# Sandwich layer in fp32: second item's tiles shifted by one column group, masks used a slot later, e computed from PSUM on VectorE

**Trace summary.** How to read it: one execution, slowest core, us unless ns; L and a number is a source line. 1 busy time by engine, 2 the same in 40 slices (tenths; PEclk the granted TensorE clock), 3 DMA queues, 4 the chain that set the end, 5 groups by cost and what they waited for, 6 DMA issues and landing times.

```text
span 219.1 us, 8117 instructions; the slowest of 8 cores (215.1 to 219.1 us)
## 1 busy us (share of the span) xinstructions
PE 186.7 (85%) x3600; PEld 163.0 (74%) x3600; DVE 112.6 (51%) x331; ACT 84.8 (39%) x163; POOL 100.2 (46%) x149
## 2 busy tenths in 40 slices
PE   7675899999999996998998987999998599759880
PEld 2465688889897785886887976999996497648770
DVE  3457338729559572514563404334765334584663
ACT  3241554554432426072524264523222604228520
POOL 1049547765663616524654055745452452930011
PEclk9998899999999997699999999999999859999998
DMA  5999200000000000000000000000000000000001
GB/s 116 237 285 274 87 4 6 3 3 3 4 4 3 3 3 0 3 3 3 0 3 4 3 3 3 3 3 3 3 3 27 0 3 0 0 3 27 0 25 28
DMA packets 5972, 6.52 MB, mean 30 GB/s; under 512 B 560, under 2 KB 4016, under 8 KB 5936
## 3 DMA queue, kind: packets, MB, share of 16 engines
q1 hardware_dynamic: 5936, 5.98, 10.2%
HBM read 5.45 MB, written 0.52 MB: 27 GB/s over the span
## 4 chain that ended last, share of the span: by engine, by line
PE 54%; DVE 18%; issue 8%; ACT 7%; POOL 6%; DMA 3%; SPq 1%; POOLq 0%; DVEq 0%; ACTq 0%
PE ps L327 8%; PE ps L328 8%; PE ps L420 6%; PE ps L372 5%; PE ps L359 4%; PE ps L410 4%; PE ps L347 4%; PE ps L326 4%; PE ps L475 4%; DMA kkv<-w_qk 3%; DVE wt L775 3%; DVE pm L772 3%; PE ps L392 3%; ACT L602 2%; DVE qs L728 2%
## 5 line engine op out<-in xcount | busy, mean ns | idle before, releaser
L772 DVE TENSOR_TENSOR pm<-ps,table 128x512 f32<-128x512 f32 x32 | 20.6, 684 | 24.1 <-PE ps L420 23.3
L635 ACT ACTIVATE pds<-ps 128x512 f32<-128x512 f32 x16 | 9.6, 598 | 55.3 <-PE ps L372 55.3
L837 POOL TENSOR_TENSOR pds<-pds,table 128x256 f32<-128x256 f32 x16 | 11.7, 731 | 42.1 <-ACT pds L635 42.1
L826 POOL TENSOR_TENSOR root<-ve,minus_half 128x2 f32<-128x2 f32 (+1 forms) x18 | 11.9, 665 | 29.4 <-DVE ve L687 26.9
L775 DVE TENSOR_TENSOR wt<-ps,table 128x512 f32<-128x512 f32 x32 | 20.5, 680 | 3.4 <-PE ps L420 3.4
L372 PE MATMUL ps<-pm,kkv 128*32 128x128 f32 x512 | 17.8, 277 | 5.1 <-DVE pm L772 2.9
L372 PEld LDWEIGHTS ps<-pm,kkv 128*32 128x32 f32 x512 | 12.7, 109 | 9.2 <-issue 3.5
L327 PE MATMUL ps<-hid_lo,wh_hi 128*128 128x256 f32 x64 | 16.8, 300 | 1.0 <-DVE qs L728 0.5
L728 DVE TENSOR_TENSOR qs<-ps,table 128x256 f32<-128x256 f32 x16 | 6.7, 423 | 21.4 <-ACT kt L581 21.4
L327 PE MATMUL ps<-gel_lo,wh_hi 128*128 128x256 f32 x64 | 16.2, 292 | 1.7 <-DVE gel_lo L759 1.0
L737 DVE SCALAR_TENSOR_TENSOR pre<-ps,scale,silu 128x256 f32<-128x256 f32 x16 | 7.4, 482 | 18.7 <-ACT silu L602 18.7
(11 more groups left out here) (124 smaller groups left out, 525.8 us busy)
## 6 DMA issues: line engine op xcount, KB each, us to landing
kkv<-w_qk SPq DMA_DIRECT2D x2, 256.0 KB, 5.6
kkv<-w_kv SPq DMA_DIRECT2D x2, 256.0 KB, 6.6
gel<-w SPq DMA_DIRECT2D x2, 256.0 KB, 8.9
pre<-h SPq DMA_DIRECT2D x2, 256.0 KB, 8.9
ring<-h SPq DMA_DIRECT2D x2, 256.0 KB, 8.0
x<-h SPq DMA_DIRECT2D x2, 256.0 KB, 8.4
out<-outt SPq DMA_DIRECT2D x4, 128.0 KB, 1.9
table<-tables SPq DMA_DIRECT2D x1, 384.0 KB, 8.3
```

Source lines behind the costliest of these rows:

```text
L635: fn(pds[:, p % 2].rearrange("p i k t -> p (i k t)"), x_v, ACT.Copy).then_inc(s_pdc, 1)
L772: tt(pm[:, i], a_v[:, i], lower, ALU.mult).then_inc(s_m, 1)
L826: tt(root[:, i, cs], ve[:, i, cs], minus_half[:, cs], ALU.pow).then_inc(s_root[name], 1)
L837: tt(p_part, p_part, gain[:, c * P:(c + 1) * P].unsqueeze(1).to_broadcast([P, 2, P]), ALU.mult).then_inc(s_pg, 1)
```

**Starting point.**

| what | value |
|---|---|
| time, median of 3 runs | 221.52 us (221.11 to 225.9) |
| the profiled execution's own time | 220.94 us |
| span of its slowest core | 219.1 us |
| spans of the 8 cores | 215.1 to 219.1 us |
| granted TensorE clock of that core | 0.958 |
| busy: PE / PEld / DVE / ACT / POOL | 186.7 / 163.0 / 112.6 / 84.8 / 100.2 us |

**Task.**

```python
def step(carry, qkv):                      # per token
    C_prev = GAMMA * C_QV                  # GAMMA = 0.99
    k_C = einsum('bhk,bhkv->bhv', k_t, C_prev)
    G = GAMMA * G + k_t[..., :, None] * k_C[..., None, :]
    S_K = GAMMA * S_K + k_t[..., :, None] * k_t[..., None, :]
    C_QV = C_prev + q_t[..., :, None] * v_t[..., None, :]
    S_C = einsum('bhij,bhjv->bhiv', S_K, C_QV)
    o_t = einsum('bhk,bhkv->bhv', q_t, S_C - G)

def ffn(x):
    h = silu(tlin(x, w1)) * tlin(x, w2)    # 128 -> 512
    h = gelu(tlin(h, h1))                  # 512 -> 512, exact gelu
    h = gelu(tlin(h, h2))
    return tlin(h, w3)                     # 512 -> 128

x = x + layernorm(attention(layernorm(x)) @ Wo)
x = x + layernorm(ffn(layernorm(x)))
```

**Change tried.** The pipeline of a pair is one slot deeper. In slot s TensorE first makes the scores of pair s and the weights of pair s-2; then the state products, the mask products of pair s-1 and the outputs of pair s-3; then the fills. VectorE masks scores and weights at the start of the slot, and the results are used in the next one. The items' products lie in one PSUM bank each (banks 6 and 7, columns: P, D, S updates, outputs, E updates). The tiles of item 1 are one column group on from those of item 0, and the loops go over items inside parts; so the outputs of item 1 come out two heads on, for which the rows of Wo are turned on the host and its q is copied by two DMAs into a turned tile qr. VectorE makes e with two operations straight from PSUM, and ScalarE's one copy of all products (768 columns where all are there) waits for e. The high halves of the hidden tiles go from GpSimd to ScalarE. The fills are in a new order, alternate between banks 0 and 1, and in slots 18 to 24 have banks of their own; layernorms are split in two steps, with slots of their own.

```diff
+    put(-2, "xt.0.0")
+    put(-1, "qk.0.0", "qk.0.1")
+    put(0, "kv.0.0", "qk.0.2", "kv.0.1", "qk.0.3")
+    put(1, "kv.0.2", "kv.0.3")
+    put(2, "xt.1.0", "turn.0.0", "qk.1.0", "kv.1.0")
+    put(3, "qk.1.1", "turn.1.0", "kv.1.1", "qk.1.2")
+    put(4, "qk.1.3", "turn.2.0", "kv.1.2", "kv.1.3", "xt.2.0")
+    put(5, "qk.2.0", "turn.3.0", "kv.2.0")
+    put(6, "qk.2.1", "turn.4.0", "kv.2.1", "wo.0.0")
+    put(7, "qk.2.2", "turn.5.0", "kv.2.2")
+    put(8, "qk.2.3", "kv.2.3", "xt.3.0")
+    put(9, "xt2.0.0", "qk.3.0", "kv.3.0", "gu.0.0", "gu.0.1", "gu.0.2", "gu.0.3")
+    put(10, "qk.3.1", "turn.8.0", "kv.3.1", "h1.0.0", "wo.1.0")
+    put(11, "qk.3.2", "turn.9.0", "kv.3.2", "h1.0.1")
+    put(12, "qk.3.3", "turn.10.0", "kv.3.3", "h2.0.0")
+    put(13, "xt2.1.0", "turn.11.0", "h2.0.1", "gu.1.0", "gu.1.1", "gu.1.2", "gu.1.3")
+    put(14, "turn.12.0", "h1.1.0", "wo.2.0")
+    put(15, "turn.13.0", "h1.1.1", "w3.0.0")
+    put(16, "xt2.2.0", "h2.1.0", "h2.1.1")
+    put(17, "gu.2.0", "gu.2.1", "gu.2.2", "gu.2.3", "wo.3.0")
+    put(18, "w3.1.0", "wo.3.1")
+    put(19, "h1.2.0", "h1.2.1")
+    put(20, "xt2.3.0", "xt2.3.1", "h2.2.0")
+    put(21, "gu.3.0", "gu.3.1", "gu.3.2", "gu.3.3")
+    put(22, "h2.2.1", "h1.3.0", "h1.3.1")
...
+def turned(h, i):
+
+    return (h + i) % 4
...
-        x_v, ot_v = ps[:, X_BANK, :], ps[:, OT_BANK, :]
+        x_v = ps[:, X_BANK:X_BANK + 2, :]
+        D_COLS, S_COLS, O_COLS, E_COLS = slice(P, 2 * P), slice(2 * P, 2 * P + 2 * DK), slice(320, 448), slice(448, 512)
+        d_r, s_r, o_r, e_r = (ring[:, :, :, c.start - P:c.stop - P] for c in (D_COLS, S_COLS, O_COLS, E_COLS))
...
+            def rotate(u, gp):
+                sp.wait_ge(s_qs, NG * u + 2 * gp + 2)
+                sp.dma_start(qr[DK:, u % 2, gp], qs[0:P - DK, u % 2, 2 * gp + 1]).then_inc(s_qr[gp], 16)
+                sp.dma_start(qr[0:DK, u % 2, gp], qs[P - DK:, u % 2, 2 * gp + 1]).then_inc(s_qr[gp], 16)
+
+            rotate(0, 0)
...
+            def q_of(b, gp, i, cu):
+                return qr[:, b, gp, cols(cu)] if i else qs[:, b, 2 * gp, cols(cu)]
...
             def pd_state(p, u, b, gp, c, cu):
 
...
+                pe.wait_ge(s_oc, p)
+                if c >= 2:
                     pe.wait_ge(s_s, sums_up_to(p - 2))
+                for part in range(2):
+                    for i in range(2):
+                        state = s_r[:, (p - 1) % 8, i] if c == 1 else s_sum[:, gp, i]
+                        for h in range(4):
+                            mm(x_v[rows(turned(h, i)), i, cols(part)], state[rows(h), part * DK:(part + 1) * DK],
+                               qs[rows(h), b, 2 * gp + i, cols(cu)], start=(part == 0), stop=False, skip_group_check=True)
+
+            def outputs_state(p, u, b, gp, c, cu, opened):
+
+                pe.wait_ge(s_oc, p + 2)
+                if c >= 2:
+                    pe.wait_ge(s_es, sums_up_to(p - 2))
+                for part in range(2):
+                    for i in range(2):
+                        state = e_r[:, (p + 1) % 8, i] if c == 1 else e_sum[:, gp, i]
+                        src = q_of(b, gp, i, cu) if part else e_part[:, p % 2, i]
+                        for h in range(4):
+                            r = rows(turned(h, i))
+                            mm(x_v[rows(turned(h, 2 * i)), i, O_COLS], state[r, part * DK:(part + 1) * DK], src[r, :],
+                               start=(part == 0 and not opened), stop=False, skip_group_check=True)
+
+            def pd(p, u, b, gp, c, cu, opened):
...
+                pe.wait_ge(s_oc, p)
+                if cu == 0:
+                    pe.wait_ge(s_kk, NG * u + 2 * gp + 2)
+                pe.wait_ge(s_m, 2 * p + 2)
                 for i in range(2):
...
                     for part in range(2):
                         for h in range(4):
...
+                            m = mm(x_v[rows(turned(h, i)), i, cols(part)], kkv[:, b, 2 * gp + i, cu, part, rows(h)], pm[:, p % 2, i, h, :],
+                                   start=(not opened and part == 0), stop=True, skip_group_check=True)
+                if c < NC - 1:
+                    for i in range(2):
                         for h in range(4):
...
+                return m
+
+            def outputs(p, u, b, gp, c, cu, opened):
+
+                pe.wait_ge(s_oc, p + 2)
+                pe.wait_ge(s_wt, 2 * p + 2)
                 for i in range(2):
                     for h in range(4):
...
             def weights(p, u, b, gp, c, cu):
 
                 pe.wait_ge(s_e, p + 1)
+                pe.wait_ge(s_oc, p + 1)
+                if cu == 0:
+                    pe.wait_ge(s_qr[gp], 32 * (u + 1))
+                if p == U * PAIRS - 1:
+                    pe.wait_ge(s_wt, 2 * p)
+                elif p == U * PAIRS - 2:
+                    pe.wait_ge(s_m, 2 * U * PAIRS)
+                    pe.wait_ge(s_wt, 2 * p)
                 for i in range(2):
...
+                    q, e, d = q_of(b, gp, i, cu), e_part[:, p % 2, i], d_r[:, (p + 1) % 8, i]
                     for part, at_rest, moving in ((0, q, e), (1, d, q)):
...
+                        for r in range(4):
+                            m = mm(w_v[:, i, r, :], at_rest[rows(r), :], moving[rows(r), :], start=(part == 0), stop=(part == 1),
                                    skip_group_check=True)
                 return m
 
...
             def slots(first, end, low_zero):
                 for slot in range(first, end):
...
+                    i0, i1, i2, i3 = (pair(slot, lag) for lag in range(4))
+                    if i0 or i2:
+                        for kind, u, n in SCHEDULE[slot - 1]:
+                            if PLACE[kind, u, n][0] in SCORE_BANKS:
+                                wait_freed(kind, u, n)
+                    if i0:
+                        last = scores(*i0)
+                    if i2:
+                        last = weights(*i2)
+                    if i0 or i2:
+                        last.then_inc(s_aw, 1)
+                    opened = False
                     if i1 and i1[4]:
                         pd_state(*i1)
...
+                        opened = True
+                    if i3 and i3[4]:
+                        outputs_state(*i3, opened)
+                        opened = True
                     if i1:
...
+                        last = pd(*i1, opened)
+                        opened = True
+                    if i3:
+                        last = outputs(*i3, opened)
+                    if i1 or i3:
                         last.then_inc(s_o, 1)
...
+                    masked = not i0 and not i2
+                    for kind, u, n in SCHEDULE[slot]:
+                        if PLACE[kind, u, n][0] in SCORE_BANKS and not masked:
+                            if i0:
+                                pe.wait_ge(s_m, 2 * slot + 2)
+                            if i2:
+                                pe.wait_ge(s_wt, 2 * (slot - 2) + 2)
+                            masked = True
                         fill(u, kind, n, low_zero)
                         if kind == "xt" and u == 0:
                             keep_warm(WARM_XT)
...
+            high_half(0)
             for slot in range(FIRST_SLOT, END_SLOT):
...
+                i1, i3 = pair(slot, 1), pair(slot, 3)
+                if i1 or i3:
                     act.wait_ge(s_o, slot)
+                    if i1:
+                        act.wait_ge(s_e, i1[0] + 1)
                     if slot == 6:
...
+                        act.wait_ge(s_split, NRAW - 6)
+                    first = P if i1 else O_COLS.start
+                    end = S_COLS.stop if not i3 else E_COLS.stop
+                    fn(ring[:, slot % 8, :, first - P:end - P], x_v[:, :, first:end], ACT.Copy).then_inc(s_oc, 1)
+                for kind, u, n in scalar_fills(slot):
                     fill(u, kind, n)
...
                     dve.wait_ge(s_aw, slot + 1)
                 if i0:
                     for i in range(2):
...
+                        tt(pm[:, slot % 2, i], a_v[:, i], lower, ALU.mult).then_inc(s_m, 1)
+                if i2:
                     for i in range(2):
...
+                        tt(wt[:, slot % 2, i], w_v[:, i], lower, ALU.mult).then_inc(s_wt, 1)
...
+                        tt(wt[:, slot % 2, i], w_v[:, i], lower, ALU.mult).then_inc(s_wt, 1)
+
+            def e_of(slot):
+                p, c = pair(slot, 1)[0], pair(slot, 1)[4]
+                if p == 0:
+                    dve.wait_ge(s_late, 16)
+                dve.wait_ge(s_o, slot)
+                tt(scaled[:], x_v[:, :, 0:P], gain[:, c * P:(c + 1) * P].unsqueeze(1).to_broadcast([P, 2, P]), ALU.mult).then_inc(s_pg, 1)
+                dve.wait_ge(s_pg, p + 1)
+                tt(e_part[:, p % 2], scaled[:], x_v[:, :, D_COLS], ALU.subtract).then_inc(s_e, 1)
 
             nc.vector.memset(minus_half[:], -0.5)
             nc.vector.memset(ones[:], 1.0)
             nc.vector.memset(warm[:], 0.0).then_inc(s_set, 1)
```

(182 more changed lines are left out.)

101 lines of the change are left out of this document (27 added, 74 removed).

**After the run.** Change in run time: +5.4%.

The changed kernel took 233.84 us (median of 4 runs) against 221.76 us for the kernel before on the same chip: a ratio of 1.0541, 95% interval 1.0477 to 1.0605. It is 5.4% slower. In some executions the cores of a die get a lower clock and take longer; all ratios here leave these out, while the medians of times do not.

The account below looks back on a forecast made before the run. The prediction took TensorE as the bound where the change acts. From 221.5 us, minus 8 (tiles), 8 (masks) and 5 (tail), plus 17 (bank waits), came 217.5; 0.5 for the clock gave 217.0 us, range 208 to 228.

Parts of the forecast that it names:

- The one cost: Slots 2 to 13: third fill waits behind e, the wider product copy, k's copy and q's scaling; 17 us of new idle.
- one gain: State products: both items' tiles run side by side, each of 24 state blocks falling from 0.81 to 0.47 us; 8 us.
- the two other gains: Masks used a slot later remove 8 us of waits and gaps; other layers put into the tail's waits save 5 us.
- the sign of the clock: TensorE's clock: a quieter TensorE may be throttled less, taken as 0.5 us saved.
- The tail: End of the kernel: other layers are put where TensorE waits for activations, saving some 5 of 15 us idle.
- the masks: From 27 to 165 us: masks used a slot later remove waits before L372 and most of 9 us of gaps; 8 us.
- The prediction's case for a slower kernel: Shifted tiles don't overlap (+8 us) and VectorE, with masks ahead, comes late to e (+3): 228 us; chance of slower 0.23.

**Why the prediction was wrong.**

The forecast was 217 us, 2% faster, with 208 to 228 us as range and a chance of 0.23 for slower; the changed kernel took 233.8 us. The sum had five terms. The one cost was seen and nearly rightly priced, and one gain came; the steps that failed are the two other gains and the sign of the clock. The tail was off by 8.2 us, the masks by 5.1 us, the clock by 3.8 us or more.

**Main cause of the slower kernel: the third fill's wait for its bank.** In slots 2 to 13 TensorE stood idle before the third fill until VectorE had made e, ScalarE had copied up to 768 columns of products (0.81 us) and what the first fill had made (k: 0.38 us), and VectorE had read the rest of it (the scaling of q: 0.43 us). The prediction had taken 17 us for this; in the trace the waits over 0.4 us of these slots are 20.2 us, where before they were 1.5 us. With nothing changed but ScalarE copying the first fill ahead of the products, they fell to 7.9 us, the kernel took 222.7 us, and the ratio to the kernel before fell from 1.0541 to 1.0001. This step was right in mechanism and close in size, 18.7 us net; it was set off against gains that did not come. The excess over 17 us stands in slots 2 and 4, where the waits were 3.65 and 3.21 us; the other ten are 1.3 us each on average. In slot 4 VectorE began e 2.0 us after the products had ended, since its masks stood before it. No run moved the masks.

**Right: the shifted tiles run side by side.** Forecast was a fall of a state product's weight loads from 0.81 to 0.47 us, 8 us in all. It fell to 0.40 us, and with the shift alone taken back the kernel took 241.1 us, 7.6 us more by the ratios. The page "TensorEngine Tiling (Array Packing)" of the Trainium skill says under Key Properties that different tiles can execute weight loads and matmuls in parallel; the trace agrees, now also for two tiles that read the same 32 partitions.

**Wrong: 8 us of old gaps would go, since masks are used a slot later.** The prediction gave nearly the whole idle time between 27 and 165 us to the masks. The list of waits of the kernel before (TensorE's line, releaser: total, times, longest) shows less:

```profile
PE ps L327 <- DVE pre L737: 4.7, 3, 1.6
...
PE ps L444 <- DVE xn L707: 3.9, 2, 2.3
...
PE ps L372 <- DVE pm L772: 2.9, 4, 0.9
```

The gaps over 0.4 us that ended with a masked tile (pm) were four, 0.90, 0.50, 0.90 and 0.57 us, 2.9 us in all; in the kernel after there is none. The rest was of other kinds, which the change leaves alone: the feed-forward layer's first bank waits for the gated product (pre; 1.58 and 1.57 us before, 1.36 and 1.15 us after), and many gaps are under 0.5 us. A look at what ended each gap would have cut this term to 3 us.

**Wrong in sign: 5 us less in the tail.** This is the largest error. Gaps over 0.4 us in the tail, those for masks left out, went from 7.9 us to 11.1 us. The longest had been 2.28 us, and the fills put between did not cover the one that took its place: TensorE waited 5.74 us for the normalised last chunk. On VectorE the layernorm ln3 of another unit stood before it, and beside this ran four subtractions of GpSimd, until 205.49 us; TensorE went on at 206.33 us. With the last chunk normalised ahead of ln3 the wait was 4.8 us and ended with the subtractions. The next fill in TensorE's order (h2) reads what they write, so it could not have filled the whole of this gap either; no run tried another order.

**Wrong in sign: 0.5 us for a clock that would be throttled less.** The granted clock of the two dies fell from 0.97 and 0.96 to 0.93 and 0.92. The stretches of the kernel after show it following a wait:

```profile
49.00:51.00 2.00, 0.00 (x0) 0.00 (x0) 1.48 (x4) 0.39 (x1) 0.00 (x0) 1.00 0.00 0
51.00:52.00 1.00, 0.00 (x0) 0.00 (x0) 0.27 (x1) 1.00 (x3) 0.45 (x1) 0.69 0.00 0
52.00:53.00 1.00, 0.79 (x3) 0.79 (x4) 0.15 (x1) 0.19 (x1) 0.00 (x0) 0.50 0.00 0
53.00:58.00 5.00, 5.00 (x57) 4.67 (x59) 1.61 (x3) 2.50 (x5) 2.59 (x4) 0.50 0.09 26
58.00:59.00 1.00, 1.00 (x60) 0.83 (x58) 0.54 (x1) 0.00 (x0) 1.00 (x1) 0.90 0.06 16
```

The columns are the stretch, its length, the busy time of TensorE, its weight loads, VectorE, ScalarE and GpSimd, then the granted clock and two columns of DMA. This is the wait of 3.21 us in slot 4. While TensorE stands idle the clock falls to 0.50, which is 1.2 of 2.4 GHz, and it stays there for nearly seven microseconds, most of them full of work. A wait so costs more than its length.

**The ledger.** 221.5 - 7.6 (states) - 2.9 (masks) + 3.2 (tail) + 18.7 (bank waits) = 232.9 us, against 233.8 measured. What is left out is of both signs. The gaps over 0.4 us of the start went from 7.0 to 5.8 us and those of the feed-forward layer's first bank from 3.6 to 2.5 us, while a new one of 1.4 us stands ahead of the branch on the flag. And the clock took some 3 us, an estimate: TensorE's busy time fell by 4.3 us, where the side-by-side tiles alone should have taken off 7.6. It may be more: in stretches at the lower level TensorE was busy for 30 us, against 16 us before, so if all that work took twice as long there, the cost was 7 us. With 3.3 us for the clock the sum of all these is 235.3 us, so single terms are good to 1 or 2 us only. That waits bring the clock down is read from the traces and from the return to 0.94 when they shrank; no run held the clock alone.

The prediction's case for a slower kernel had 228 us, from tiles that do not overlap and VectorE late for e behind its masks. The first did not happen. The second did, in slots 2 and 4. Neither is the main reason why the kernel is slower: that is the smaller gains, which it did not name, beside a known cost that came in full.

**What to carry to other kernels.**

Before an idle stretch is credited to a cause, list its gaps one by one with what ended each; only those that end on the thing that is changed can go. When a copy out of PSUM is made to wait for another engine, everything behind it in its engine's order waits too: here it was enough to let the copy that frees a fill bank go first to win back 12 us. And a gain in TensorE's busy time has to be set against the new waits: here 7.6 us gained by the tiles stood against 18.7 us of waits.

**What the runs showed of the hardware that was not expected.**

- Two 32x32 tiles that read the same 32 partitions and write to different ones, here in different banks, run at the same time: 32 weight loads in 0.40 us, 12.5 ns each, where with both items' tiles on one diagonal they took 25 ns each (0.81 us).
- The clock fell to its lower level in a wait of 1.6 us as well as in the one of 3.2 us: in the kernel before, TensorE waited from 83.5 to 85.1 us, and the stretch shows

```profile
84.00:85.00 1.00, 0.00 (x0) 0.00 (x0) 0.49 (x2) 0.75 (x2) 0.00 (x0) 0.90 0.00 0
85.00:86.00 1.00, 0.95 (x4) 0.96 (x5) 0.38 (x1) 0.00 (x0) 0.85 (x2) 0.50 0.00 0
```

  Not each wait of that length is followed by it: after one of 1.57 us, which ended at 133.39 us in the same kernel, the clock stayed at 1.00:

```profile
132.00:133.00 1.00, 0.00 (x0) 0.00 (x0) 0.14 (x1) 0.99 (x3) 0.00 (x0) 1.00 0.00 0
133.00:134.00 1.00, 0.61 (x5) 0.61 (x6) 0.73 (x2) 0.19 (x1) 0.58 (x1) 1.00 0.00 0
134.00:135.00 1.00, 1.00 (x22) 0.87 (x24) 0.32 (x1) 0.83 (x2) 0.92 (x3) 1.00 0.00 0
```

- An operation of VectorE on one column took 0.67 us beside GpSimd's subtractions and 0.16 us otherwise.
